# Causal row maxima: two key chunks reduced in one pass for two of four heads, through a difference on ScalarE

## What was changed

For query tiles 4 to 7 (those with two or more whole chunks), and for the two heads of one side (side 0 for even tiles, side 1 for odd ones), chunks 0 and 1 are reduced together, since max(a, b) = b + Relu(a - b). Job GAP: TensorE accumulates q.k0 and (-q).k1 in a bank, and ScalarE writes Relu of it to one of three SBUF buffers (`above`). Job REST: TensorE computes q.k1 again, and VectorE adds `above` and takes the maximum in one instruction. The result goes to column 1 of `part`; column 0 keeps LOWEST. So 64 of the 192 plain reductions become 32 Relu on ScalarE and 32 adding maxima on VectorE, and 32 matmuls of 512 columns are added. The negated queries are written by GpSimd, two instructions in each step, into the upper half of the query rows, which the causal attention has free. In the schedule a GAP job counts half of its columns. ScalarE takes the Relu of a slot behind that slot's exponential and copies.

The diff, with the bookkeeping of the GpSimd waits cut:

```diff
--- before.py
+++ after.py
@@ -66,6 +66,10 @@
 ROW_LOADS = SIDES * (len(Q_RUNS) + len(K_RUNS))
 
 SPAN_WIDTHS = (1024, 512)
+
+
+WHOLE, GAP, REST = 0, 1, 2
+GAP_RING = 3
 
 CAUSAL_ORDER = [(0, 1, 2, 3), (3, 2, 1, 0), (0, 1, 2, 3), (3, 2, 1, 0)]
 WINDOW_SPANS = STEPS * S // SPAN_WIDTHS[0]
@@ -842,15 +846,17 @@
 
         g = groups[x][1]
         if windows:
-            return [(x, j, g * TG, 0, GW, 1) for j in range(HG)]
+            return [(x, j, g * TG, 0, GW, 1, WHOLE) for j in range(HG)]
         found = []
         for t in range(g * TG, (g + 1) * TG):
             diag = t * TK // BANK
             own = (t + 1) * TK - diag * BANK
             heads = min(PAIRS, 1 << (BANK // own).bit_length() - 1)
             turns = [side * PAIRS + pair for pair in range(PAIRS) for side in (1, 0)]
-            found += [(x, j, t, c, BANK, 1) for c in range(diag) for j in turns]
-            found += [(x, j, t, diag, own, heads) for j in turns if j % heads == 0]
+            halved = range(t % SIDES * PAIRS, (t % SIDES + 1) * PAIRS) if diag > 1 else ()
+            found += [(x, j, t, c, BANK, 1, (GAP, REST)[c] if j in halved and c < 2 else WHOLE)
+                      for c in range(diag) for j in turns]
+            found += [(x, j, t, diag, own, heads, WHOLE) for j in turns if j % heads == 0]
         return found
 
     units = [u for x in range(GROUPS) for u in units_of(x)]
@@ -869,7 +875,7 @@
         weight[n + 1] = weight[n] + (GW - units[n - LEAD][2] if 0 <= n - LEAD < len(units) else GW)
     cols = [0]
     for y in jobs:
-        cols.append(cols[-1] + y[4] * y[5])
+        cols.append(cols[-1] + y[4] * y[5] // (2 if y[6] == GAP else 1))
     due = [(weight[LEAD + first_unit[x] - BEHIND + 1], cols[group_jobs[x]]) for x in range(GROUPS)]
     job_slot, at, n = [], (0, 0), 0
     while len(job_slot) < len(jobs):
@@ -884,6 +890,21 @@
         at = to
     job_slot = [job_slot[i // SIDES * SIDES] for i in range(len(jobs))]
     jobs_at = [[i for i in range(len(jobs)) if job_slot[i] == n] for n in range(SLOTS)]
+    gaps = [i for i in range(len(jobs)) if jobs[i][6] == GAP]
+    reduced = [i for i in range(len(jobs)) if jobs[i][6] != GAP]
+    rests = [i for i in range(len(jobs)) if jobs[i][6] == REST]
+    first_reduced = {x: min(i for i in reduced if jobs[i][0] == x) for x in range(GROUPS)}
+    first_gap = {k: min(i for i in gaps if groups[jobs[i][0]][0] == k) for k in range(STEPS)} if gaps else {}
+    negated_from = NQ // 2
+
+    def use_of(i):
+
+        return ("gap" if jobs[i][6] == GAP else "job", i)
+
+    def gap_of(i):
+
+        x, j, t, c, *_ = jobs[i]
+        return gaps.index(next(a for a in gaps if jobs[a][:4] == (x, j, t, c - 1)))
     turn_slot = [job_slot[group_jobs[x] - 1] + TURN for x in range(GROUPS)]
     TILES = S // P
     STORES = S // (2 * TT * P)
@@ -940,6 +961,7 @@
         neg_done, split_1, split_2, top_turned = (
             m.sem(n) for n in ("neg_done", "split_1", "split_2", "top_turned"))
         top_copied = m.sem("top_copied")
+        gap_done, above_done, negated = m.sem("gap_done"), m.sem("above_done"), m.sem("negated")
         tops_in = [m.sem(f"tops_in{i}") for i in range(2)]
         cb_scaled, cb_turned, late_upper, late_lower, bias_added = (
             m.sem(n) for n in ("cb_scaled", "cb_turned", "late_upper", "late_lower", "bias_added"))
@@ -948,6 +970,7 @@
             scb = w["scb"]
         else:
             x_other = m.sb("x_other", [P, 2, C])
+            above = m.sb("above", [P, GAP_RING, BANK])
         own_first, own_done = m.sem("own_first"), m.sem("own_done")
 
         def wait_stored(engine):
@@ -1003,12 +1026,12 @@
                 order += values_of + [("job", i) for i in singles]
             order += [("turn_top", x) for x in turned_in(n)]
         ring = [y for x in order for y in ([("job", x[1]), ("job", x[1] + 1)] if x[0] == "jobs" else
-                                           [x] if x[0] in ("job", "turn_top") else [])]
+                                           [use_of(x[1])] if x[0] == "job" else [x] if x[0] == "turn_top" else [])]
         place = {x: n for n, x in enumerate(ring)}
         reads_before = {}
         for n, x in enumerate(ring):
-            reads_before[n] = reads_before.get(n - 1, {"job": 0, "turn_top": 0}) | {
-                x[0]: reads_before.get(n - 1, {"job": 0, "turn_top": 0})[x[0]] + 1}
+            before = reads_before.get(n - 1, {"job": 0, "gap": 0, "turn_top": 0})
+            reads_before[n] = before | {x[0]: before[x[0]] + 1}
 
         def bank_of(*use):
             return m_bank[place[use] % M_RING]
@@ -1017,7 +1040,7 @@
             n = place[use] - M_RING
             if n >= 0:
                 what = ring[n][0]
-                pe.wait_ge({"job": m_free, "turn_top": top_copied}[what], reads_before[n][what])
+                pe.wait_ge({"job": m_free, "gap": above_done, "turn_top": top_copied}[what], reads_before[n][what])
 
         with nc.Block() as block:
             @block.sync
@@ -1193,7 +1216,7 @@
                 def maxima(i):
 
 
-                    x, j, t, c, n, heads = jobs[i]
+                    x, j, t, c, n, heads, kind = jobs[i]
                     k, g = groups[x]
                     pair = place_of(j)[1]
                     sides = [place_of(jobs[i + a][1])[0] for a in range(SIDES if windows else 1)]
@@ -1206,7 +1229,7 @@
                                 pe.wait_ge(scr["first_in"][piece], 16 * ROW_LOADS)
                         for half in range(g * 2 // QG + 1) if k else ():
                             pe.wait_ge(qk_in[k - 1][half], 16 * ROW_LOADS)
-                    wait_bank(pe, "job", i)
+                    wait_bank(pe, *use_of(i))
                     if windows:
                         wait_bank(pe, "job", i + 1)
                     if windows and not i:
@@ -1232,6 +1255,16 @@
                                                  start=False, stop=(n >= GW // WQ - 2), skip_group_check=True)
                                 if n == GW // WQ - 1:
                                     last.then_inc(m_done, 1)
+                    elif kind == GAP:
+
+                        rows = slice(sides[0] * SIDE, sides[0] * SIDE + TERM_ROWS)
+                        bank, away = bank_of("gap", i), PAD + NQ + t * P - negated_from
+                        pe.matmul(bank[:], QA[rows, at, PAD + t * P:PAD + (t + 1) * P],
+                                  KA[rows, at, PAD + c * BANK:PAD + (c + 1) * BANK], start=True, stop=False)
+                        pe.wait_ge(negated, SIDES * (k + 1))
+                        pe.matmul(bank[:], QA[rows, at, away:away + P],
+                                  KA[rows, at, PAD + (c + 1) * BANK:PAD + (c + 2) * BANK], start=False, stop=True
+                                  ).then_inc(gap_done, 1)
                     else:
                         for h in range(heads):
                             for a, side in enumerate(sides):
@@ -1327,6 +1360,17 @@
                         act.activation(top_rows[:, n % 2], bank_of("turn_top", n)[0:TOPS, 0:GW], ACT.Copy
                                        ).then_inc(top_copied, 1)
 
+                def keep_above(slot):
+
+                    for i in jobs_at[slot]:
+                        if jobs[i][6] == GAP:
+                            n = gaps.index(i)
+                            act.wait_ge(gap_done, n + 1)
+                            if n >= GAP_RING:
+                                act.wait_ge(m_free, reduced.index(rests[n - GAP_RING]) + 1)
+                            act.activation(above[:, n % GAP_RING], bank_of("gap", i)[:], ACT.Relu
+                                           ).then_inc(above_done, 1)
+
                 exp_scale = act.alloc_register(f"{tag}_exp_scale")
                 act.wait_ge(w["fit_9"], 2 * (LAYER + 1))
                 act.reg_load(exp_scale, w["exp_scale"][0:1, LAYER:LAYER + 1].bitcast(U32))
@@ -1344,6 +1388,7 @@
                             n_half += 1
                             if windows and half == 0 and u:
                                 copy_top(slot - 1)
+                    keep_above(slot)
                     if windows:
                         if u is None:
                             copy_top(slot)
@@ -1378,11 +1423,13 @@
 
                 for slot in range(SLOTS + INVERT_LAG):
                     for i in jobs_at[slot] if slot < SLOTS else ():
-                        x, j, t, c, n, heads = jobs[i]
+                        x, j, t, c, n, heads, kind = jobs[i]
                         k, g = groups[x]
+                        if kind == GAP:
+                            continue
                         bank = bank_of("job", i)
                         dve.wait_ge(m_done, n_job + 1)
-                        if not windows and x and i == group_jobs[x - 1]:
+                        if not windows and x and i == first_reduced[x]:
 
                             dve.wait_ge(top_done, x)
                         if windows:
@@ -1400,6 +1447,13 @@
```

(48 more changed lines are left out.)

## What the kernel has to compute

```python
scores = jnp.einsum('bhqd,bhkd->bhqk', q, k) * DIM_K ** (-0.5)
causal_mask = jnp.triu(jnp.ones((S, S), dtype=bool), k=1)
scores = jnp.where(causal_mask[None, None], m_inf, scores)
attn = jax.nn.softmax(scores, axis=-1)          # needs the row maximum
out = jnp.einsum('bhqk,bhkd->bhqd', attn, v)
```

## Baseline

| | before |
|---|---|
| time, median of 3 runs | 533.54 us (532.9 to 534.02) |
| span of the profiled execution, slowest core (core 2) | 532.8 us |
| spans of the 8 cores | 516.4 to 532.8 us |
| PE busy over the span | 436.9 us, 82% |
| VectorE (DVE) busy | 341.5 us, 64% |
| ScalarE (ACT) busy | 283.5 us, 53% |
| GpSimd (POOL) busy | 139.1 us, 26% |

### Its profile

How to read it: one execution, slowest core, us unless ns; L and a number is a source line. 1 busy time by engine, 2 the same in 40 slices (tenths; PEclk the granted TensorE clock), 3 DMA queues, 4 the chain that set the end, 5 groups by cost and what they waited for, 6 DMA issues and landing times. The chain is left out here.

```text
span 532.8 us, 14781 instructions; the slowest of 8 cores (516.4 to 532.8 us)
## 1 busy us (share of the span) xinstructions
PE 436.9 (82%) x5802; PEld 261.0 (49%) x5802; DVE 341.5 (64%) x805; ACT 283.5 (53%) x413; POOL 139.1 (26%) x297
## 2 busy tenths in 40 slices
PE   1669768888679528899988999999999999996676
PEld 0669733555346326699981333323334433332355
DVE  3635355435234015999739898998898899774065
ACT  3446541444345514655540355776677787887523
POOL 1412017221223323754100221023521010000155
PEclk9999955768778968999995597998899999999779
DMA  7777758757532241012565112323001010000012
GB/s 216 164 175 207 208 134 176 141 123 151 115 77 47 53 94 54 7 52 81 155 161 143 53 37 52 92 66 84 3 2 25 23 25 1 24 2 22 13 31 71
DMA packets 57181, 44.76 MB, mean 84 GB/s; under 512 B 14104, under 2 KB 51192, under 8 KB 57112
## 3 DMA queue, kind: packets, MB, share of 16 engines
q1 hardware_dynamic: 57112, 43.82, 33.8%
HBM read 26.95 MB, written 13.11 MB: 75 GB/s over the span
## 5 line engine op out<-in xcount | busy, mean ns | idle before, releaser
L1341 ACT ACTIVATE causal_probs<-causal_s_bank 128x1024 f32<-128x1024 f32 (+3 forms) x160 | 138.9, 895 | 47.6 <-PE causal_s_bank L1120 30.6
L1404 DVE TENSOR_REDUCE causal_part<-causal_m_bank 128x1 f32<-128x512 f32 x192 | 119.0, 683 | 13.5 <-PE causal_m_bank L1239 12.1
L1239 PE MATMUL causal_m_bank<-key_rows,query_rows 48*128 48x512 f16 (+1 forms) x320 | 107.5, 398 | 11.4 <-DVE causal_part L1404 5.4
L1120 PE MATMUL causal_s_bank<-query_rows,key_rows 52*128 52x256 f16 (+3 forms) x640 | 101.1, 269 | 0.9 <-DMA query_rows<-causal_top_rows 0.2
L1188 PE MATMUL causal_o_bank<-causal_probs,causal_V 128*17 128x256 f32 (+3 forms) x1280 | 94.4, 369 | 1.3 <-ACT o_sb L1317 1.1
L1394 DVE TENSOR_REDUCE window_part<-window_m_bank 128x4 f32<-128x512 f32 x64 | 41.2, 686 | 58.7 <-PE window_m_bank L1230 58.7
L1400 DVE CUSTOM_DVE_ANT_0 causal_junk<-causal_m_bank,masks 128x256 bf16<-128x256 f32 (+1 forms) x128 | 63.7, 552 | 8.9 <-PE causal_m_bank L1239 8.4
L1120 PEld LDWEIGHTS causal_s_bank<-query_rows,key_rows 52*128 52x128 f16 x640 | 37.4, 97 | 57.9 <-issue 30.6
L1341 ACT ACTIVATE window_probs<-window_s_bank 128x1024 f32<-128x1024 f32 x32 | 32.8, 1024 | 53.9 <-PE window_s_bank L1157 53.9
L1239 PEld LDWEIGHTS causal_m_bank<-key_rows,query_rows 48*128 48x128 f16 x320 | 27.9, 96 | 46.1 <-DVE causal_part L1404 26.2
L284 POOL TENSOR_TENSOR at<-at,inv 64x1024 f32<-64x1024 f32 (+1 forms) x12 | 21.6, 1804 | 77.4 <-DMA inv<-attn_inv 77.2
(11 more groups left out here) (160 smaller groups left out, 719.5 us busy)
## 6 DMA issues: line engine op xcount, KB each, us to landing
window_V<-values SPq DMA_DIRECT2D x16, 272.0 KB, 4.1
values<-first_v_rows SPq DMA_DIRECT2D x8, 272.0 KB, 4.1
values<-middle_v_rows SPq DMA_DIRECT2D x8, 272.0 KB, 3.0
causal_V<-values SPq DMA_DIRECT2D x8, 272.0 KB, 4.3
X<-in_x SPq DMA_DIRECT2D x8, 256.0 KB, 8.3
q_parts<-first_parts SPq DMA_DIRECT2D x8, 256.0 KB, 3.7
k_parts<-first_parts SPq DMA_DIRECT2D x8, 256.0 KB, 3.9
at<-o_sb SPq DMA_DIRECT2D x32, 64.0 KB, 3.0
```

Of the source, the lines that this page charges most:

```text
L1120: last = pe.matmul(bank[:, off:GW], KA[rows, at, PAD + kb * P:PAD + (kb + 1) * P], QA[rows, at, PAD + g * GW + off:PAD + (g + 1) * GW], st ...
L1239: last = pe.matmul(bank_of("job", i + a)[:, h * n:(h + 1) * n], QA[rows, at + h, PAD + t * P:PAD + (t + 1) * P], KA[rows, at + h, PAD + c ...
L1341: act.activation(probs[:, u % PROBS, HE * half:HE * (half + 1), off:GW], s_bank[:, n_half % 2, :, off:GW], ACT.Exp, scale=exp_scale).then_ ...
L1404: ins = dve.tensor_reduce(part[:, j, t, c:c + 1], bank[:, 0:n], AX, ALU.max)
```

## On the chip

Change in run time: +6.5%.

The changed kernel takes 569.35 us (566.51 to 579.93) against 533.22 us of the kernel before on the same chip: a ratio of 1.0646, with an interval of 1.054 to 1.0752. By the ratio it is 34 us slower. In some executions of every kernel here the cores of one die show a lower granted clock and the time is a few per cent longer; such executions count in the median times, but ratios and their intervals leave them out. The profiled execution has a span of 566.3 us (cores from 551.2 to 566.3 us; core 5 is the slowest).

The account below looks back on a forecast made before the run. VectorE was taken to bound most of the causal attention; its 19 us gain was capped near 5 us by ScalarE, half of that lost to stalls, matmuls and spread: 533.5 - 2.5 = 531.0 us, range 524 to 540 us.

Parts of the forecast that it names:

- the prediction's sum: Whole kernel: VectorE wins about 19 us, ScalarE caps that near 5 us, half is lost: 533.5 - 2.5 = 531.0 us.
- VectorE bounds the causal attention, and would win about 19 us: Causal attention: VectorE busy 18.43 to 19.43 of 20 us; 39.7 us of reductions removed, 20.3 us of adding maxima added.
- ScalarE's added 19 us cap the gain near 5 us: 310 to 490 us: ScalarE busy 133.4 of 180 us; with 19 us more, at 87%, it needs 175 us.
- half of the cap: Of the 5 us gain, half taken as lost to bank stalls, extra matmuls and unevenly spread differences, leaving 2.5 us.
- a bank of a difference stays taken until the exponential is done: Ring of three banks: ScalarE finishes the exponential ahead first, about 1 us, so the ring stalls more often.
- an uneven spread: Differences unevenly spread in the causal attention; counted with bank stalls and extra matmuls as losing half the 5 us.
- the strongest way to a slower kernel: ScalarE's slots: 1.0 + 0.6 us against 1.25, 0.35 us in each of 32, less about 5 us: 540 us; slower 0.38.
- 32 more matmuls make TensorE stall more: TensorE in the causal attention: 32 added matmuls, counted with stalls and spread as losing half the 5 us gain.

## Looking back

### Why the prediction was wrong

**There are two causes, of about equal size.** The forecast was 531.0 us with 524 to 540 us as its range, 2.5 us less than before; the kernel takes 34 us more. The first cause is an instruction that the prediction's sum didn't have. It priced VectorE, ScalarE and TensorE and left out GpSimd, which negates the queries: 8 instructions of 2.77 us. They are not dear by their sum, 22 us on an engine busy 28% of the span, but by their place in an in-order queue. At the start the negation stands ahead of the first split of the maxima and waits for a DMA, and the split comes at 298.40 us for maxima that were ready at 289.3 us; TensorE stands 6.2 us. In the last step the negation stands behind a scaling for which GpSimd had waited 13.0 us idle, and TensorE, which is in order too, stands 7.1 us. With those two pairs of instructions in other places of GpSimd's order and nothing else changed, the ratio to the kernel before fell from 1.0646 to 1.0291: 19 of the 34 us lost. The stretch from VectorE's first instruction of the causal attention to GpSimd's last split (here called the phase; median of 8 cores, one execution) is 210.9 us before, 240.4 us in the changed kernel and 228.6 us with the negations moved, which makes it 12 us. With the negation added alone to the kernel before, two executions took 548.15 and 550.32 us against 531.29 us, and the phase 225.2 us.

The second is the differences themselves. Without any negation the ratio was 1.0293 and the phase 228.2 us, the same as with it moved: 15.5 us by the ratio, 17.3 us by the phase. So the omitted instruction doesn't make the miss by itself, as 546.76 us without it is still above the range. The largest part of this second cost that a run shows is the place of the Relu in ScalarE's order, told below.

**That VectorE bounds the causal attention, and would win about 19 us.** VectorE's busy time did fall, from 157.4 to 129.0 us of 180, though part of that is only that less work was done in the same time. No run shows a net gain from it: even without negation, 2.9% (15.5 us) was lost. An engine that is busy 92 to 97% of a stretch was taken for the one that sets its length. With its work reduced, its idle time before plain reductions grew from 12.1 to 49.6 us, all waiting for TensorE; without the negation it is still 31.2 us. Whether the relief is worth something that other costs outweigh, the runs don't separate.

**That ScalarE's added 19 us cap the gain near 5 us.** The size was right (32 Relu, 18.9 us, 597 ns each). But a cap by busy shares says how much can be won at best; it says nothing about waits, and a forecast of 2.5 us won, half of the cap, had no row under it.

**That a bank of a difference stays taken until the exponential is done.** This was right: 1.6 us from the last matmul to the end of the Relu in one place of the trace, and 20 us of waiting of TensorE for the Relu (12.8 and 7.5 us). With 26 of the 32 Relu put ahead of the exponential of their slot these waits fell to 5.6 us, the ratio from 1.0291 to 1.0179, 6 us, and the phase from 228.6 to 216.3 us, 12 us. The step that failed is the weight: it was folded, with the matmuls and an uneven spread, into 2.5 us, where it was worth 6 to 12 us by itself.

**That the strongest way to a slower kernel is ScalarE's sum in a slot** (1.6 us of work where a slot lasts 1.25, 11 us in 32 slots, less 5 us won by VectorE, so 540 us). The kernel without negation, at 546.76 us, lies beyond it. The 11 us are near the 12 us of phase that the Relu's place is worth, but that isn't a proof of the step: with the Relu first, ScalarE has the same work in the same slots, and the time came back all the same. What counted was the order. The 5 us taken off for VectorE didn't come.

**That 32 more matmuls make TensorE stall more.** They don't show: with one matmul for each difference in place of two the ratio was 1.0296 against 1.0293. That is shown where TensorE loses 20 us to waits for the Relu and has room for them; with the Relu first it wasn't tried.

**What goes with it: the clock.** Early in the causal attention the clock granted to TensorE is at its lower level, 1.2 GHz (0.50 in the rows), in the kernel before too (from 281 to 304 us on its slowest core), and it rises at different times on different cores. Over 290 to 330 us, four cores of the changed kernel have a mean of 0.50 to 0.59 and phases of 242.8 to 244.7 us; the other four have 0.69 to 0.74 and 237.2 to 238.1 us. So some 6 us of the slowest core's time go with the low clock; how far it is a cause and how far it follows from the waits isn't separated. The stall at the start isn't needed for it: with the negations moved two cores had 0.50 over the same stretch, and phases of 232.4 and 232.8 us where the other six had 223.0 to 229.2. With the Relu first no core was under 0.75, so a part of those 12 us goes with the clock as well; cores of the two runs with 0.74 to 0.83 are still some 9 us apart (223.0 to 228.4 and 215.4 to 220.1 us).

In the run without negation, cores 3 and 1, 310 to 320 us (PE, PEld, DVE, ACT, POOL, clock):

```profile
core 3: us, PE busy (x) PEld busy (x) DVE busy (x) ACT busy (x) POOL busy (x), PEclk, DMA share, GB/s
...
310.00:320.00 10.00, 8.97 (x72) 3.04 (x68) 6.53 (x17) 4.78 (x7) 0.00 (x0) 0.50 0.18 46
```

```profile
core 1: us, PE busy (x) PEld busy (x) DVE busy (x) ACT busy (x) POOL busy (x), PEclk, DMA share, GB/s
...
310.00:320.00 10.00, 8.12 (x104) 2.97 (x100) 8.17 (x20) 6.05 (x10) 0.00 (x0) 1.00 0.30 72
```

The matmuls of 512 columns by which VectorE's banks are filled, in the same 10 us, first on core 3, then on core 1 (count, busy us, mean ns):

```profile
L1271 PE MATMUL causal_m_bank<-key_rows,query_rows 48*128 48x512 f16 x8 | 4.1, 608 | 1.0 <-ACT causal_above L1370 0.9
...
L1271 PE MATMUL causal_m_bank<-key_rows,query_rows 48*128 48x512 f16 x12 | 4.0, 386 | 1.7 <-ACT causal_above L1370 1.3 <-DVE causal_part L1454 0.4
```

At the low clock such a matmul takes 608 ns, at the high one 386 ns (the counts 72 and 104 are of different parts of the program, as core 1 is further on). The fourth group of the first step takes 26.5 us on core 3 and 20.5 us on core 1, from one reduction to `causal_top` to the next. The Trainium skill, TensorE: Matmul & The Clock Gate, Part 1: The HAM clock gate, says that the throttled clock is the default and that activity releases it. The trace agrees in part: on core 5 of the changed kernel the clock fell between 286 and 287 us, after TensorE had been busy for only 0.6 us of 283 to 286; but it also stood at 0.50 from 310 to 330 us with TensorE shown busy for 19.59 of 20 us.

**What stays open.** With the negations moved and the Relu first, the kernel is still 1.8% (9.5 us; interval 0.8 to 2.8%) slower than before, and its phase 5.4 us longer, though VectorE has 19 us less to do. Six of the 32 Relu still stand behind the exponential, ScalarE still has its 19 us, TensorE its 32 matmuls, and the jobs are spread over the slots in another way, a difference counting for half its columns; none of these was tried from there, the spread nowhere by itself. With the Relu cut to one column (166 ns) and still behind the exponential, the ratio was 1.0224 and the phase 220.9 us, which is between the two but frees the bank earlier as well, so it doesn't say how much is ScalarE's time. Differences that cost ScalarE nothing and hold no bank were not tried.

### What to carry to other kernels

List every engine that a change gives work to, the helpers too, and for each find what stands ahead of it and behind it in its queue: two pieces of work of 5.6 us each on a mostly idle engine cost 12 us of the phase and 19 us by the ratio, because one sat ahead of a short step that others wait for and the other behind a wait for a DMA. An engine's share of busy time doesn't show that less work for it shortens the stretch; in a ring of buffers the time for which each is held counts, and a Relu of 0.6 us behind an exponential of 1.02 us held one for 1.6 us. That order alone, for 26 of 32 Relu, was worth 6 us by the ratio and 12 us of the phase. Where a new piece of work of a helper reads data that is there early, put it in the queue ahead of waits, and behind the steps that others wait for.

### What the runs showed of the hardware

GpSimd took 2.77 us to multiply 48 x 1024 elements in f16 by a constant, 2.7 ns for each of the 1024 columns; VectorE's reduction of 512 columns takes 0.69 us, 1.3 ns for each. The Trainium skill, GPSIMD Engine Reference, 4.1 Engine selection, calls operations of one input on GpSimd "roughly line-rate", and its opening has VectorE about twice as fast for ordinary arithmetic by elements. The two instructions measured here differ in operation, type and memory, so they compare the engines only roughly; by them this instruction doesn't run at the rate of VectorE and is nearer to the second sentence, and it's the measured 2.77 us that counts here.

ScalarE's Relu from a bank takes 166 ns for one column and 592 ns for 512. So a Relu of a quarter of the columns (128) is an estimated 270 ns, on a straight line between these two: a quarter of the columns for nearly half of the time.
